# A hypergraph convolution block: new prologue and end iterations, and the incidence squared as three bfloat16 products

## What was changed

- From the fourth group on (`in_parts`), S is accumulated from three bfloat16 products for each graph. The incidence holds only 0 and 1, so it is exact in bfloat16; the inverse counts Be are split on GpSimd into a bfloat16 value and two rests (`split_inverses`), GpSimd multiplies the incidence by the whole inverses into the first bfloat16 part (`weigh_high`), and ScalarE by the two rests into the other parts, eight ACTIVATEs of 128 columns for four. The float32 copy of the turned incidence is dropped there; the bfloat16 one has two buffers. The first three groups keep the float32 product, with operands in rows of `h_sq` and `z_sb`.
- Prologue: the first rows are turned and split ahead of the first incidence; ScalarE spreads the columns of the first group between the two halves of W1; VectorE computes the second incidence ahead of scaling the first matrix; t is spread by a transpose of a broadcast column; the order of the first iteration is new on all engines.
- `at_high` stands ahead of `weigh_edges` on ScalarE.
- End: VectorE normalises the third-last group, the last sums of squares go from GpSimd to VectorE, the last group's z rows and statistics have a place of their own, all hidden blocks come ahead of `mix`, and the last store is split in three (2, 1 and 1 graphs). `q_sum` and `h_raw` lie in PSUM.

```diff
         inc_bf = sb("inc_bf", [P, G4, P], BF16)
-        inc_t = sb("inc_t", [P, 2, G4, P])
-        inc_t_bf = sb("inc_t_bf", [P, G4, P], BF16)
+        inc_t_bf = sb("inc_t_bf", [P, 2, G4, P], BF16)
         group_w = sb("group_w", [P, 3 * G4], BF16)
...
         inv = sb("inv", [P, 2 * G4])
+        inv_bf = sb("inv_bf", [P, 2, G4], BF16)
+        inv_rest = sb("inv_rest", [P, 2, G4])
         d_inv = sb("d_inv", [P, 2, G4])
         d_inv_all = sb("d_inv_all", [P, 2, P * G4])
-        edge_inc = sb("edge_inc", [P, 2, G4, P])
+        edge_inc = sb("edge_inc", [P, 2, 3, G4, P], BF16)
         at_sb = sb("at_sb", [P, 2, G4, P])
...
-        def sums_bank(k, off):
-            return ps_adj if isinstance(k, int) and grp(k, off) == 0 else ps_y
+        def in_parts(k, off):
+            return not (isinstance(k, int) and grp(k, off) < 3)
+        def whole(k, off, i):
+            g = grp(k, off)
+            home = h_sq[:, 2 * g + i] if g < 2 else z_sb[:, 2 * i:2 * i + 2].rearrange("p a d -> p (a d)")
+            return home.rearrange("p (j i) -> p j i", i=P)
+        def z_rows_of(k, off):
+            if isinstance(k, int) and grp(k, off) == GROUPS - 1:
+                return h_sq[:, 0:2].rearrange("p h (c d) -> p (h c) d", d=d_in)
+            return z_sb[:, :]
...
             def weigh_edges(k, off):
-                g, p = grp(k, off), off % 2
+                g = grp(k, off)
                 wait(pool, inv_ready, g + 1)
                 wait(pool, inc_t_ready, g + 1)
-                wait(pool, s_done, g - 1)
-                nc.gpsimd.tensor_tensor(edge_inc[:, p], inc_t[:, p],
+                nc.gpsimd.tensor_tensor(whole(k, off, 1), whole(k, off, 0),
                                         inv[:, 0:G4].unsqueeze(2).broadcast_to([P, G4, P]), ALU.mult
                                         ).then_inc(edge_inc_ready, 1)
+            def split_inverses(k, off):
+                g = grp(k, off)
+                wait(pool, inv_ready, g + 1)
+                wait(pool, edge_inc_ready, g)
+                rest = inv[:, 0:G4]
+                for i in range(2):
+                    if i == 1:
+                        wait(pool, inv_split, 4 * (g - 3) + 2)
+                    nc.gpsimd.tensor_tensor(inv_bf[:, i], rest, ones_sq[:, 0:G4], ALU.mult).then_inc(inv_split, 1)
+                    wait(pool, inv_split, 4 * (g - 3) + 2 * i + 1)
+                    nc.gpsimd.tensor_tensor(inv_rest[:, i], rest, inv_bf[:, i], ALU.subtract).then_inc(inv_split, 1)
+                    rest = inv_rest[:, i]
+            def weigh_high(k, off):
+                g, p = grp(k, off), off % 2
+                wait(pool, inc_t_ready, g + 1)
+                wait(pool, s_done, g - 1)
+                nc.gpsimd.tensor_tensor(edge_inc[:, p, 0], inc_t_bf[:, p],
+                                        inv[:, 0:G4].unsqueeze(2).broadcast_to([P, G4, P]), ALU.mult
+                                        ).then_inc(edge_high_ready, 1)
...
                 low_at(k, off)
-                low_at(k, off + 1)
...
                 add_pair(k, off, 0)
-                add_pair(k, off, 1)
-                add_squares(k, off)
+                residual(k, off, 1)
                 z_scale(k, off - 1, (0, 1))
-                residual(k, off, 1)
...
                 residual(k, off, 1)
+                if exists(k, off + 2):
+                    split_inverses(k, off + 2)
+                    weigh_high(k, off + 2)
                 add_pair(k, off, 0)
...
                     edge_columns(k, off + 3)
-                low_at(k, off + 1)
+                if isinstance(k, int) and grp(k, off) == 1:
+                    low_at(k, off)
+                if exists(k, off + 2):
+                    low_at(k, off + 1)
...
-            def copy_inc_t_bf(k, off):
-                g = grp(k, off)
+            def copy_inc_t(k, off):
+                g, p = grp(k, off), off % 2
                 wait(act, inc_turned, g + 1)
-                wait(act, sums_done, g)
-                nc.scalar.activation(inc_t_bf[:, :, :], turned_inc(k, off)[:, 0:256].bitcast(BF16), ACT.Copy)
-            def copy_inc_t(k, off):
-                g = grp(k, off)
                 wait(act, s_done, g - 1)
-                nc.scalar.activation(inc_t[:, off % 2], turned_inc(k, off)[:, 0:256].bitcast(BF16), ACT.Copy
-                                     ).then_inc(inc_t_ready, 1)
+                last = nc.scalar.activation(inc_t_bf[:, p], turned_inc(k, off)[:, 0:256].bitcast(BF16), ACT.Copy)
+                if isinstance(k, int) and g == 0:
+                    last.then_inc(first_inc_ready, 1)
+                if not in_parts(k, off):
+                    last = nc.scalar.activation(whole(k, off, 0), turned_inc(k, off)[:, 0:256].bitcast(BF16), ACT.Copy)
+                last.then_inc(inc_t_ready, 1)
...
                 g, p = grp(k, off), off % 2
-                wait(act, inv_ready, g + 1)
                 wait(act, inc_t_ready, g + 1)
                 wait(act, s_done, g - 1)
-                for j in range(G4):
-                    last = nc.scalar.activation(edge_inc[:, p, j], inc_t[:, p, j], ACT.Copy, scale=inv[:, j:j + 1])
+                if in_parts(k, off):
+                    wait(act, inv_split, 4 * (g - 2))
+                    for part in (1, 2):
+                        for j in range(G4):
+                            last = nc.scalar.activation(edge_inc[:, p, part, j], inc_t_bf[:, p, j], ACT.Copy,
+                                                        scale=inv_rest[:, part - 1, j:j + 1])
+                else:
+                    wait(act, inv_ready, g + 1)
+                    for j in range(G4):
+                        last = nc.scalar.activation(whole(k, off, 1)[:, j], whole(k, off, 0)[:, j], ACT.Copy,
+                                                    scale=inv[:, j:j + 1])
                 last.then_inc(edge_inc_ready, 1)
...
-            copy_inc_t_bf(0, 0)
-            copy_inc_t(0, 0)
             act.wait_ge(edge_turned, 1)
...
             nc.scalar.activation(edge_w[:, :], ps_v[:, 3, 0:graphs], ACT.Copy).then_inc(edge_copied, 1)
+            copy_inc_t(0, 0)
             for db in range(DB):
...
                 nc.scalar.activation(w1_hi[:, db], ps_v[:, db], ACT.Copy).then_inc(w1_hi_ready, 1)
-            spread_columns(0, 0)
-            copy_inc_t_bf(0, 1)
-            copy_inc_t(0, 1)
+                if db == 0:
+                    spread_columns(0, 0)
             for db in range(DB):
                 u_high(0, 0, db)
+            copy_inc_t(0, 1)
             act.wait_ge(b1_ready, 1)
...
                 h_block(k, off, 1)
-                spread_columns(k, off + 1)
+                at_high(k, off)
                 h_high(k, off, 0)
                 h_block(k, off, 2)
+                spread_columns(k, off + 1)
                 act.wait_ge(w2_turned, 1)
...
                 h_block(k, off, 3)
+                copy_inc_t(k, off + 2)
                 h_high(k, off, 1)
-                copy_inc_t_bf(k, off + 2)
-                copy_inc_t(k, off + 2)
                 square(k, off, 0)
...
                     u_high(k, off + 1, db)
+                copy_inc_t(k, off + 3)
                 weigh_edges(k, off + 2)
-                copy_inc_t_bf(k, off + 3)
-                copy_inc_t(k, off + 3)
-                at_high(k, off)
                 at_high(k, off + 1)
             def last_iteration(k, off):
-                normalise(k, off - 2)
                 h_block(k, off, 0)
                 h_block(k, off, 1)
+                h_high(k, off, 0)
                 v_high(k, off - 1, 0)
-                h_high(k, off, 0)
-                v_high(k, off - 1, 1)
                 h_block(k, off, 2)
-                square(k, off, 0)
                 h_block(k, off, 3)
                 h_high(k, off, 1)
+                v_high(k, off - 1, 1)
+                square(k, off, 0)
                 square(k, off, 1)
...
                 if exists(k, off + 3):
-                    copy_inc_t_bf(k, off + 3)
                     copy_inc_t(k, off + 3)
...
                 if exists(k, off + 2):
+                    at_high(k, off + 1)
                     weigh_edges(k, off + 2)
-                at_high(k, off + 1)
...
                 wait(dve, xb_ready, n + 1)
-                wait(dve, out_ready, G4 * (g - 1) + 2 * q + 2)
-                nc.vector.scalar_tensor_tensor(z_sb[:, 2 * q:2 * q + 2].rearrange("p a d -> p (a d)"),
+                if not (isinstance(k, int) and g == GROUPS - 1):
+                    wait(dve, out_ready, G4 * (g - 1) + 2 * q + 2)
+                nc.vector.scalar_tensor_tensor(z_rows_of(k, off)[:, 2 * q:2 * q + 2].rearrange("p a d -> p (a d)"),
                                                xb_sb[:, p, 2 * q:2 * q + 2].rearrange("p a d -> p (a d)"),
...
             def z_moments(k, off, q):
-                g, n = grp(k, off), 2 * grp(k, off) + q
+                p, n = off % 2, 2 * grp(k, off) + q
                 wait(dve, z_ready, n + 1)
```

(177 more changed lines are left out.)

14 lines of the change are left out of this document (removed).

## The computation

```python
def hypergraph_conv(x, adj, W, b):
    H = (adj != 0).astype(x.dtype)
    w = adj.reshape(N, -1)[:, :C]            # first row of adj
    xw = jnp.einsum('ncd,hd->nch', x, W)
    Dn = jnp.einsum('nce,ne->nc', H, w);  Dn = jnp.where(Dn > 0, 1.0 / Dn, 0.0)
    Be = H.sum(axis=1);                   Be = jnp.where(Be > 0, 1.0 / Be, 0.0)
    m = Be[:, :, None] * jnp.einsum('nce,nch->neh', H, xw)
    out = Dn[:, :, None] * jnp.einsum('nce,neh->nch', H, m)
    return out + b

# x: (128, 128, 256) float32, adj: (128, 128, 128) float32, d_hid = 512
h = jax.nn.relu(hypergraph_conv(x, adj, W1, b1))
h = layer_norm(h, gamma, beta)
y = hypergraph_conv(h, adj, W2, b2)
out = layer_norm_without_affine(x + y + x)
```

## Where the time went without the edit

| what | value |
|---|---|
| time, median of 3 runs | 561.27 us (560.73 to 561.33) |
| time of the profiled execution | 560.78 us |
| its span in the trace | 558.9 us |
| TensorE busy (4012 matmul records) | 540.2 us, 97% |
| VectorE, ScalarE, GpSimd busy | 434.1, 421.7, 339.6 us |
| TensorE busy in 0 to 10, 10 to 20, 20 to 30, 30 to 40, 40 to 50 us | 6.82, 7.81, 9.55, 9.08, 9.06 us |
| TensorE busy in 50 to 520 us | 470.00 us |
| TensorE busy in 520 to 530, 530 to 540, 540 to 550, 550 to 559 us | 10.00, 9.32, 7.45, 1.13 us |
| GpSimd idle ahead of the first sum of squares (L373), all groups, until ScalarE's squares | 172.5 us |
| VectorE, low part of h (L685), 64 times | 1.25 us each |
| VectorE, the two wide copies of t (L803), once | 1.96 us |
| ScalarE, the float32 copy of the turned incidence (L502); the high part of the matrix (L509) | 0.59 us; 0.63 us |

### Its profile

How to read it: one execution, slowest core, us unless ns; L and a number is a source line. 1 busy time by engine, 2 the same in 40 slices (tenths; PEclk the granted TensorE clock), 3 DMA queues, 4 the chain that set the end, 5 groups by cost and what they waited for, 6 DMA issues and landing times. The chain is left out here.

```text
span 558.9 us, 13409 instructions
## 1 busy us (share of the span) xinstructions
PE 540.2 (97%) x4012; PEld 498.6 (89%) x4012; DVE 434.1 (78%) x1048; ACT 421.7 (75%) x732; POOL 339.6 (61%) x343
## 2 busy tenths in 40 slices
PE   6999999999999999999999999999999999999983
PEld 5788999999999999999999999999999999999962
DVE  4777897777788777779777778877777877778876
ACT  3758887777878777888777787877788877777661
POOL 4575555676555577655567755556765555775653
PEclk9999999999999999999999999999999999999997
DMA  8122443234243233344134433423433422322112
GB/s 252 44 76 78 114 113 66 89 110 113 75 113 99 60 104 113 88 100 112 66 88 110 113 75 113 105 58 101 113 93 95 113 72 80 92 96 58 39 38 76
DMA packets 60744, 51.85 MB, mean 93 GB/s; under 512 B 6452, under 2 KB 56376, under 8 KB 60728
## 3 DMA queue, kind: packets, MB, share of 16 engines
q1 hardware_dynamic: 60728, 51.65, 34.3%
HBM read 34.80 MB, written 16.84 MB: 92 GB/s over the span
## 5 line engine op out<-in xcount | busy, mean ns | idle before, releaser
L373 POOL TENSOR_TENSOR sq_pair<-h_sq 128x512 f32<-128x512 f32 x64 | 84.4, 1339 | 172.5 <-ACT h_sq L491 172.5
L478 ACT ACTIVATE h_sb<-hid,b_col 128x512 f32<-128x512 f32 x128 | 87.3, 683 | 66.3 <-PE hid L1002 66.3
L1033 PE MATMUL ps_v<-w_hi,h_hi 128*128 128x258 f32 x512 | 137.2, 289 | 0.0
L1033 PE MATMUL ps_v<-w_lo,h_hi 128*128 128x256 f32 x512 | 134.0, 281 | 0.0
L1002 PE MATMUL hid<-u_hi,w_hi 128*128 128x512 f32 x256 | 104.4, 408 | 1.1 <-ACT u_hi L521 0.8
L1033 PE MATMUL ps_v<-w_hi,h_lo 128*128 128x258 f32 x512 | 103.8, 284 | 1.0 <-DVE h_lo L685 1.0
L1002 PE MATMUL hid<-u_hi,w_lo 128*128 128x512 f32 x256 | 101.0, 394 | 0.0
L537 ACT ACTIVATE out_sb<-z_sb,z_shift,z_rstd 128x256 f32<-128x256 f32 x124 | 64.4, 590 | 44.4 <-DVE z_shift L749 44.4
L1033 PEld LDWEIGHTS ps_v<-w_hi,h_hi 128*128 128x128 f32 x512 | 97.1, 190 | 0.1
L1033 PEld LDWEIGHTS ps_v<-w_lo,h_hi 128*128 128x128 f32 x512 | 96.4, 188 | 0.0
L685 DVE TENSOR_TENSOR h_lo<-h_sb,h_hi 128x1024 fp32r<-128x1024 f32 x64 | 80.0, 1250 | 9.6 <-ACT h_hi L486 4.2
(11 more groups left out here) (129 smaller groups left out, 1036.8 us busy)
## 6 DMA issues: line engine op xcount, KB each, us to landing
x_sb<-in_x SPq DMA_DIRECT2D x32, 512.0 KB, 5.8
out<-out_sb SPq DMA_DIRECT2D x31, 512.0 KB, 2.9
adj_sb<-in_adj SPq DMA_DIRECT2D x32, 256.0 KB, 5.8
d_inv_all<-d_inv_rows SPq DMA_DIRECT2D x30, 256.0 KB, 4.9
w_rows<-in_L_gnn_W SPq DMA_DIRECT2D x2, 512.0 KB, 5.4
out<-out_sb SPq DMA_DIRECT2D x2, 256.0 KB, 2.1
d_inv_rows<-d_inv SPq DMA_DIRECT2D x30, 2.0 KB, 1.4
gamma_all<-in_L_gnn_gamma SPq DMA_DIRECT2D x1, 256.0 KB, 7.4
```

The source lines that it names most:

```text
L373: nc.gpsimd.tensor_tensor(sq_pair[:, i], h_sq[:, 2 * i], h_sq[:, 2 * i + 1], ALU.add).then_inc(pair_ready, 1)
L478: nc.scalar.activation(h_sb[:, hb], ps_hid[hb % 2][:, :], ACT.Relu, bias=b1_col[:, hb:hb + 1]).then_inc(h_ready, 1)
L1033: last = nc.tensor.matmul(ps_v[:, b, 0:n], h[:, hb, nodes_b], w[:, hb, 0:n], start=(piece == 0 and i == 0), stop=(piece == 2 and i == 1))
```

## Measured

New time over old: 0.9764, so faster.

The changed kernel takes 548.03 us (median of 5 runs, 547.74 to 548.37) against 561.27 us (5 runs, 560.53 to 562.08). The ratio is 0.9764, 95% interval 0.9751 to 0.9778: 13.2 us less.

What follows compares the result with a forecast made beforehand. TensorE was taken to bound the steady state. From 561.3 us, 7 for the squaring, 2.5 for the prologue and 2 for the end were subtracted, about 550; predicted 549.8 us, range 545.5 to 554.5.

Steps and rivals of the forecast that it cites:

- The squaring: Steady groups on TensorE: twelve bfloat16 products replace four float32 ones, 0.57 instead of 0.89 us, saving about 7 us in 29 groups.
- ScalarE's doubled weighing: Steady groups on ScalarE: weighing grows from 1.28 to about 2.6 us, ends near 283.0, leaving about 1 us of slack.
- GpSimd's multiply: Steady groups on GpSimd: the new multiply, some 1.3 us, fits into idle time ahead of the squares, 5.4 us each group.
- The rival: GpSimd's new work stretches VectorE's low part of h; 0.8 us reaches TensorE in 29 groups, about 573 us; slower 0.06.
- The prologue: Start of the kernel: earlier spread columns give about 1.5 us, dropped wide copies of t and reordered waits perhaps 1 us more.
- The reason given: Prologue: the first matrix's scaling waited 2.28 us for spread columns, which ScalarE now copies before W1's second half; about 1.5 us.
- The end: End of the kernel: TensorE is busy 7.45 of 10 us from 540 to 550; the new order may win 2 us.

## Afterwards

### Why the prediction was right in its time, and where its sum was off

Forecast were 549.8 us and a range of 545.5 to 554.5; measured were 548.03 us. The main cause of the 13.2 us is less time on TensorE, which is the full engine in steady state before and after, and it comes in three parts of much the same size. With nothing but the addresses of the tiles changed, the kernel before went from 561.0 to 557.49 us. With the prologue, the orders and the end of the changed kernel as well, but the float32 squaring, it took 553.03 us. The bfloat16 squaring brings the rest, to 548.03 us. So: addresses 3.5 us, prologue, orders and end 4.5 us, squaring 5.0 us. These are differences of runs, each good to about 1 us, because TensorE reached full pace early in some executions and late in others (below, in the section on the hardware), and in some its clock fell ahead of the last products; the steady groups, which don't feel that, give 4.3 us for the addresses (0.143 us in 30 groups) and 6.5 us for the squaring.

- **The squaring was to save 0.25 us in each of 29 groups, about 7 us.** Right in mechanism and nearly in size. It went from 0.89 to 0.67 us, 0.224 us a group or 6.5 us in 29; the run with float32 put back was 5.0 us slower. The products start 0.056 us apart at the full granted clock. The Trainium skill, in "TensorE: Matmul & The Clock Gate", section "Wait — 56ns, not 53.3ns?", states 55 to 56 ns for 128 columns; the trace agrees (0.67 us for twelve).
- **Part of it is lost at the start.** With float32 squaring the third group's turned squares began 34.23 us after the first's, with bfloat16 34.77 us, though the one squaring in between with three parts is 0.22 us shorter. There GpSimd's new multiply falls on VectorE's low part of v. The changed kernel first, then the same with float32 squaring:

```profile
41.89 1.04 POOL L403 TENSOR_TENSOR edge_inc<-inc_t_bf,inv 128x512 bf16<-128x512 bf16 x1
42.12 1.36 DVE L899 TENSOR_TENSOR v_lo<-v_sb,v_hi 128x512 fp32r<-128x512 f32 x1
43.40 1.21 DVE L730 TENSOR_TENSOR h_lo<-h_sb,h_hi 128x1024 fp32r<-128x1024 f32 x1
43.86 1.91 POOL L411 TENSOR_TENSOR sq_pair<-h_sq 128x512 f32<-128x512 f32 x1 [0.92 <-ACT h_sq L533]
...
57.88 0.38 PE L1115 MATMUL ps_y<-v_lo,at_hi 128*128 128x256 f32 x1 [0.75 <-DVE v_lo L899]
```

```profile
40.82 0.69 DVE L899 TENSOR_TENSOR v_lo<-v_sb,v_hi 128x512 fp32r<-128x512 f32 x1
41.61 1.22 DVE L730 TENSOR_TENSOR h_lo<-h_sb,h_hi 128x1024 fp32r<-128x1024 f32 x1
42.60 1.40 POOL L415 TENSOR_TENSOR sq_pair<-h_sq 128x512 f32<-128x512 f32 x1 [6.90 <-ACT h_sq L534]
...
56.09 0.39 PE L1114 MATMUL ps_y<-v_lo,at_hi 128*128 128x256 f32 x1 [0.34 <-DVE v_lo L899]
```

  The low part of v takes 1.36 us beside the multiply and 0.69 us without it. That puts the low part of h 0.56 us later, counted from the first group's turned squares, and onto GpSimd's first sum of squares. The sum starts no later (it waits for ScalarE's squares in both), but takes 1.91 us instead of 1.40. GpSimd stays some 0.5 us behind from there to the power for the same group's v, and in the `mix` of that v TensorE waits 0.75 us for the low part of v instead of 0.34. That all of it is passed on this way is read from the order of the rows; no run puts the multiply elsewhere. With 0.22 us less of squaring in that stretch, 0.54 us longer means 0.8 us lost.
- **ScalarE's doubled weighing was to end with 1 us of slack, and GpSimd's multiply to fit into its idle time.** Right. In the steady group of the changed kernel weighing runs from 273.53 for 2.45 us, to 275.98, and the squaring starts at 277.09. GpSimd's idle time ahead of the sums of squares fell from 172.5 to 30.7 us in all, and TensorE doesn't wait. The row of the weighing:

```profile
273.53 2.45 ACT L572 ACTIVATE edge_inc<-inc_t_bf,inv_rest 128x128 bf16<-128x128 bf16 x8
```

- **The rival: GpSimd's work stretches VectorE's low parts and TensorE waits, 573 us.** The first half happened; the second only in the first groups, as told above, and not in the steady ones. The low part of v went from 688 ns with float32 squaring to 856 ns, the low part of h from 1225 to 1334 ns, yet TensorE is busy for all 16.15 us of a 16.15 us window there. The Trainium skill, in "SBUF — State Buffer", section "Who interferes with whom", says that a VectorE instruction with two SBUF inputs contends with a GpSimd instruction that reads SBUF; the traces agree (1.36 us beside the multiply against 0.69 us). VectorE had the slack: it waits 51.1 us in all for GpSimd's power ahead of the shift.
- **The prologue was to give 2.5 us.** Right in direction, but set too low. Between the two kernels the third group's turned squares come 2.3 us earlier in the span (67.0 against 69.3 us), some of it from the shorter products. That hides a larger gain, because the changed kernel lost the 0.8 us just told, and because TensorE reached full pace late in its profiled execution, which cost about 1.2 us. Like is to be compared with like: float32 squaring, the shorter hidden products, full pace early. With the new prologue the third group's turned squares then come at 65.3 us, with the old one at 69.3 us (the kernel before with only the block of tiles around u moved) and 68.9 us (with only W1's parts moved). So the new prologue and first iterations are worth 3.6 to 4.1 us; with the 0.5 us of the end, told next, that is about the 4.5 us above. The reason given is part of it: VectorE's wait of 2.28 us ahead of the first scaling of the matrix, for the spread columns, became one of 0.95 us for the squaring, and the scaling starts at 10.58 instead of 11.62 us (9.52 us with float32 squaring in all groups, where the prologue is the same and full pace came earlier).
- **The end was to give 2 us. This step failed.** From the turned squares of the 29th group on, the span is 60.7 us with only the addresses changed and 60.2 us with the new prologue and end beside them: the new end brought 0.5 us. The forecast took the 2.5 us in which TensorE was idle between 540 and 550 us as if they would go. They moved behind the last second-layer products. These are TensorE's last two `mix` groups in the changed kernel:

```profile
536.00 1.13 PE L1125 MATMUL ps_y<-v_sb,at_sb 128*128 128x256 f32 x4 [2.91 <-DVE v_sb L765]
538.00 2.05 PE L1125 MATMUL ps_y<-v_sb,at_sb 128*128 128x256 f32 x4 [0.87 <-DVE h_sq L774]
```

  The wait for VectorE is 2.91 us, where the two waits before were 0.97 and 1.56 us, and the four last products take 2.05 us instead of 1.13. The windows of the changed kernel tell what slowed the products (stretch, busy, granted clock, DMA share, GB/s):

```profile
533.00:536.00 3.00, 0.09 (x1) 1.00 0.01 3
536.00:537.50 1.50, 1.13 (x4) 0.87 0.06 20
537.50:538.00 0.50, 0.00 (x0) 0.50 1.03 348
538.00:540.10 2.10, 2.05 (x4) 0.50 0.46 157
```

  Before the last products the granted clock fell from 1.00 to 0.50, from the 2.4 GHz level to the 1.2 GHz level, and they ran at half pace: 0.9 us given back. In the kernel before it was 1.00 for the same products:

```profile
551.00:552.30 1.30, 1.13 (x4) 1.00 0.25 86
```

  But the new order isn't shown to be the cause of that. In the kernel before with only W1's parts moved, the waits are 0.97 and 1.57 us, as before, and the clock fell ahead of the last products all the same:

```profile
545.10:546.50 1.40, 0.00 (x0) 0.87 0.90 303
546.50:548.70 2.20, 2.07 (x4) 0.50 0.16 53
```

  So it went in two of the seven traces with the old end (this one and the one with u alone moved to the far end), and in both traces with the new one. With the old end and the clock fallen, the span from the 29th's turned squares on is 61.7 us, with the new end and the clock fallen 60.2 us. At the same clock the new end is thus worth 1.5 us of the 2 forecast. Of that, 0.6 us lies behind the last product (6.2 against 6.8 us), where the store is now split. The step failed because the idle time stayed (TensorE idles 4.7 us in all behind the 29th's turned squares, 4.3 to 4.5 us with the old end), and because 1.0 us of the gain went to a slower clock that the forecast had at nothing.

- **A term was missing from the sum: the hidden products.** They got 0.14 us shorter in each of some 30 groups, 4 us, because dropping and resizing tiles moved the block that holds u, and u with it from byte 122912 to 120928 of each partition; that block's move alone gave 5.55 us for 24 products, as in the changed kernel. The diff shows the changed tile list, and the forecast gave it no weight. With it, and with the prologue's 1 to 1.5 us more than forecast, the kernel should have been over 5 us faster than forecast. The 1.5 us too many at the end, the 0.8 us lost in the first groups, the half us too many in the squaring and the 1.2 us by which full pace came later took most of that back, and the time came out 1.8 us from the forecast. That the forecast came so near is luck: errors of both signs nearly cancel.

### What to carry to other kernels

When one engine is full, a change is worth what it takes from that engine's stream, measured from start to next start: 0.22 us a group here, although it put 100 us more work on GpSimd. At the ends of a kernel idle time seldom vanishes with a new order; ask which chain ends last, and read the granted clock of the last products before a difference there is put down to the order. And when tiles are added, dropped or resized, compare the pace of the products that were not touched: moving one pair of operands was worth 4.3 us here, the rewritten squaring 6.5 us.

### What the runs showed of the hardware

- The pace of back-to-back products of 512 columns with float32r operands depends on where weights and moving operand lie in SBUF: 227 ns from start to start in the changed kernel after the first three products, against 233 ns in the kernel before (evenly in one group, by turns 231 and 236 ns in the next). W1's parts moved alone made the pace 227 ns too, with everything else in place (557.25 us). The Trainium skill, in "TensorE: Matmul & The Clock Gate", section "Step-by-step: what each phase is for", says that TensorE has two independent SBUF read ports and that loading the next weights doesn't steal read bandwidth from the running matmul. No run here shows whether the 6 ns come from the two reads or from something else; shown is that they come and go with the addresses alone.
- TensorE reached full pace at different times in executions with the same first products. These are the first transposes of W1 and the first squaring, in the changed kernel and then in the run with float32 squaring in all groups:

```profile
6.83 1.11 PE L1154 MATMUL ps_v<-ident,w_rows 128*128 128x128 f32 x4
...
8.63 1.91 PE L1031 MATMUL ps_adj<-h_sq 128*128 128x128 f32 x8
```

```profile
6.80 0.66 PE L1153 MATMUL ps_v<-ident,w_rows 128*128 128x128 f32 x4
...
8.32 1.16 PE L1030 MATMUL ps_adj<-h_sq 128*128 128x128 f32 x8
```

  The same products take 1.11 and 1.91 us in one and 0.66 and 1.16 us in the other: in the squaring 213 ns from record to record against 112 ns. That is about half the pace, as at a granted clock of 0.50 at the end of the kernel; but the granted clock reads 1.00 in this stretch (6.80 to 10.40 us) in both traces, so that what held the products back isn't shown. The first group's turned squares then start 32.3 us into the span in the one and 31.0 us in the other. That difference is no gain or loss of either kernel, and differences of that size between single runs aren't read as one here.
- The second layer's products of 256 and 258 columns hardly changed when all tiles were moved to the changed kernel's addresses (5.859 before, 5.854 us a group after).
